# First four x blocks transposed by TensorE, x loads one at a time, constants last; Wo loads spread over three heads and one Wo tile begun in the last head

## The diff under test

There are four things. (1) SyncE loads the identity first, then x blocks 0 to 2, each issued after the one before has landed, and the other constants after them; ScalarE and VectorE no longer wait for the constants at the start. The layer norm's second half (reciprocal and XN) of a block is moved behind the statistics of the next block, and XN has four buffers in place of two. (2) Blocks 0 to 3 are transposed by TensorE (pe_turn: 16 transposes into PSUM) and copied to XT by ScalarE (act_turn); blocks 4 to 15 by the DMA as before. The V units are reordered: the first group of blocks 0 to 3, then pairs, then the second group of the last four blocks. The four loads of WvB wait for one XN block each, and those of Wq wait until block 15 is transposed. (3) The eight half tiles of Wo 0 to 3 are issued three, three and two in heads 12, 13 and 14; w0 and w1 are loaded in the O projection, behind Wo 11, and w2 behind Wo 15. ScalarE's act_abs and TensorE's pe_gsum for w0 and w1 move to later tiles of the O projection. (4) Heads 0 to 13 of Wo tile 2 are multiplied within head 15, two heads behind each of its last seven logits pieces.

```diff
...
@@ -67,8 +69,10 @@
 def proj_units():
 
     units = []
-    for b in range(16):
-        units += [("V", 0, b), ("V", 1, b)]
+    units += [("V", 0, b) for b in range(4)]
+    for b in range(4, 16):
+        units += [("V", 1, b - 4), ("V", 0, b)]
+    units += [("V", 1, b) for b in range(12, 16)]
     for cc in range(16):
         units += [("Q", cc, 0), ("Q", cc, 1)]
     units += [("K", 0, t) for t in range(4)]
@@ -109,6 +113,8 @@
             put += 1
         if n == 9 and h < NH - 1:
             out.append(("A", 0, 0))
+        if n >= 5 and h == NH - 1:
+            out.append(("O", 2 * (n - 5), 2 * (n - 5) + 2))
     return out
 
 
@@ -173,7 +179,8 @@
     XT.append(at("XT_oth", 16 * TQ, BF16, HO + 64 * KB))
     Qb = at("Qb", 16 * TQ, BF16, HO + 96 * KB)
     Xf = [at("Xf%d" % i, D, F32, HO + 96 * KB + 8 * KB * i) for i in range(3)]
-    XN = [at("XN%d" % i, D, BF16, HO + 120 * KB + 4 * KB * i) for i in range(2)]
+    XN = [at("XN%d" % i, D, BF16, [HO + 120 * KB, HO + 124 * KB, C2, C2 + 4 * KB][i])
+          for i in range(4)]
     KT = [at("KT%d" % i, T, BF16, C2 + 4 * KB * i) for i in range(2)]
     V.append(at("V2", 16 * 512, BF16, RW))
     Pb = [at("P%d" % i, 1280 + 256 * i, BF16,
...
@@ -212,6 +219,18 @@
         return w[j % 4][:, k:k + 128]
 
 
+    def pe_turn(e, b):
+
+        e.wait_ge(S["xn_done"], b + 1)
+        if b >= 2:
+            e.wait_ge(S["xt_ev"], 2 * b - 2)
+        for x in range(2):
+            ps = bank(2 * (b % 2) + x).bitcast(BF16)
+            for c in range(8):
+                k = (8 * x + c) * 128
+                ii = e.transpose(ps[:, c * 128:(c + 1) * 128], XN[b][:, k:k + 128], ident[:, :])
+            ii.then_inc(S["tp_mm"], 1)
+
     def pe_unit(e, n, c0, c1):
         kind, a, b = UNITS[n]
         bk = 4 + n % 2
@@ -219,7 +238,10 @@
             e.wait_ge(S["pu_ev"], n - 1)
         if kind == "V":
             if a < 2:
-                e.wait_ge(S["xt_st%d" % (b % 2)], 16 * (b // 2 + 1))
+                if b < NTP:
+                    e.wait_ge(S["xt_ev"], 2 * b + 2)
+                else:
+                    e.wait_ge(S["xt_st%d" % (b % 4)], 16 * ((b - NTP) // 4 + 1))
             elif b == 0:
                 e.wait_ge(S["wv%d_ld" % a], 16 if a == 2 else 16 * PARTS_WV)
             wv = WvB if a == 1 else WvA
@@ -312,7 +334,13 @@
         return ii
 
     def pe_prog(e):
+        e.wait_ge(S["ident_ld"], 16)
+        pe_turn(e, 0)
         for n in range(FILLS[0][0]):
+            if n == 32:
+                e.wait_ge(S["cst"], 64)
+            if n + 1 < NTP:
+                pe_turn(e, n + 1)
             pe_unit(e, n, 0, 16)
         for h in range(NH):
             for kind, i, k in head_items(h):
@@ -322,6 +350,12 @@
                     pe_unit(e, FILLS[h][0] + i, 8 * k, 8 * k + 8)
                 elif kind == "A":
                     pe_pv(e, h, 0, 0, 8)
+                elif kind == "O":
+                    if i == 0:
+                        e.wait_ge(S["wo_ld2"], 16 * PARTS_WO)
+                        e.wait_ge(S["o_ev"], 28)
+                    for half in range(2):
+                        pe_oproj(e, 2, half, i, k)
                 else:
                     pe_pv(e, h - 1, 1, 8 * i, 8 * i + 8)
         e.wait_ge(S["o_ev"], 30)
@@ -331,7 +365,7 @@
                 pe_pv(e, 15, 1, 0, 16)
                 e.wait_ge(S["ex_done"], 12 * NH)
             for half in range(2):
-                pe_oproj(e, dd, half, 0, 15)
+                pe_oproj(e, dd, half, 14 if dd == 2 else 0, 15)
         pe_pv(e, 15, 0, 0, 8)
         e.wait_ge(S["o_ev"], 32)
         for dd in range(16):
@@ -340,9 +374,9 @@
                 e.wait_ge(S["om_ev"], 2 * (dd - 3) + 2)
             for half in range(2):
                 pe_oproj(e, dd, half, 15 if dd < 3 else 0, 16).then_inc(S["om_mm"], 1)
-            if dd == 4:
+            if dd == 10:
                 pe_gsum(e, 0)
-            if dd == 8:
+            if dd == 13:
                 pe_gsum(e, 1)
         for j in range(NGU):
             e.wait_ge(S["qt_done"], j + 1)
@@ -409,7 +443,16 @@
 
     def act_std(e, b):
         e.wait_ge(S["ln_var"], b + 1)
-        e.activation(sm[b % 2][:, 3:4], sm[b % 2][:, 2:3], AF.Sqrt).then_inc(S["ln_std"], 1)
+        e.activation(sm[b % 2][:, 3:4], sm[b % 2][:, 1:2], AF.Sqrt, bias=sm[3][:, 0:1]).then_inc(
+            S["ln_std"], 1)
+
+    def act_turn(e, b):
+        for x in range(2):
+            e.wait_ge(S["tp_mm"], 2 * b + x + 1)
+            dst = XT[b % 2][:, 8 * x * TQ:8 * (x + 1) * TQ].rearrange("p (k s) -> p k s", k=8)
+            src = bank(2 * (b % 2) + x).bitcast(BF16).rearrange("p (k s) -> p k s", k=8)
+            e.activation(dst[:, :, (b // 2) * 128:(b // 2) * 128 + 128], src, AF.Copy).then_inc(
+                S["xt_ev"], 1)
 
     def act_exp(e, h, i, k):
         n = place(h, i)
@@ -440,8 +483,7 @@
                          bias=bias[:, 48 + dd:49 + dd]).then_inc(S["om_ev"], 1)
 
     def act_abs(e, j):
-        first = 16 * PARTS_W if j % 4 < 2 else 16
-        e.wait_ge(S["w_ld%d" % (j % 4)], first + 16 * (j // 4))
+        e.wait_ge(S["w_ld%d" % (j % 4)], 16 * (j // 4 + 1))
         if j >= 2:
             e.wait_ge(S["qt_done"], j - 1)
             e.wait_ge(S["g_mm"], j - 1)
@@ -464,16 +506,19 @@
                      AF.Square).then_inc(S["sq_done"], 1)
 
     def act_prog(e):
-        e.wait_ge(S["cst"], 80)
+        act_std(e, 0)
+        act_std(e, 1)
+        act_turn(e, 0)
+        for n in range(32):
+            if n < 3:
+                act_std(e, n + 2)
+                act_turn(e, n + 1)
+            elif n % 2 and n < 25:
+                act_std(e, (n + 7) // 2)
+            act_unit(e, n)
+        e.wait_ge(S["cst"], 64)
         e.activation(bqs[:, :], bias[:, 0:16], AF.Copy, scale=-SCL).then_inc(S["misc"], 1)
         e.wait_ge(S["misc"], 1)
-        for b in range(4):
-            act_std(e, b)
-        for b in range(16):
-            act_unit(e, 2 * b)
-            act_unit(e, 2 * b + 1)
-            if b + 4 < 16:
-                act_std(e, b + 4)
         for n in range(32, FILLS[0][0]):
             act_unit(e, n)
         for h in range(NH):
@@ -485,14 +530,15 @@
                         act_unit(e, FILLS[h][0] + i)
                 elif kind == "A":
                     act_o(e, h, 0)
-                elif i:
+                elif kind == "B" and i:
                     act_o(e, h - 1, 1)
         act_o(e, 15, 1)
         act_o(e, 15, 0)
-        act_abs(e, 0)
         for dd in range(16):
             act_om(e, dd)
-            if dd == 3:
+            if dd == 7:
+                act_abs(e, 0)
+            if dd == 10:
                 act_abs(e, 1)
         for j in range(NGU):
             if j:
@@ -533,13 +579,17 @@
         own(e, ii)
         if b >= 2:
             e.wait_ge(S["xn_done"], b - 1)
-        own(e, e.bn_aggr(m[:, 0:2], s[:, :]))
-        e.tensor_scalar(m[:, 2:3], m[:, 1:2], EPS_LN, None, AL.add).then_inc(S["ln_var"], 1)
+        e.bn_aggr(m[:, 0:2], s[:, :]).then_inc(S["ln_var"], 1)
+
+    def dve_xn(e, b):
+        xf, m = Xf[b % 3], sm[b % 2]
         e.wait_ge(S["ln_std"], b + 1)
         own(e, e.reciprocal(m[:, 6:7], m[:, 3:4]))
-        if b >= 2:
-            e.wait_ge(S["xt_st%d" % (b % 2)], 16 * (b // 2))
-        e.tensor_scalar(XN[b % 2][:, :], xf[:, :], m[:, 0:1], m[:, 6:7], AL.subtract,
+        if NTP <= b - 4:
+            e.wait_ge(S["xt_st%d" % (b % 4)], 16 * ((b - 4 - NTP) // 4 + 1))
+        elif b >= 4:
+            e.wait_ge(S["tp_mm"], 2 * (b - 4) + 2)
+        e.tensor_scalar(XN[b % 4][:, :], xf[:, :], m[:, 0:1], m[:, 6:7], AL.subtract,
                         AL.mult).then_inc(S["xn_done"], 1)
 
     def dve_min(e, h, i, k):
@@ -627,9 +677,12 @@
     def dve_prog(e):
         own(e, e.memset(eps[:, 0:1], EPS_RMS))
         dve_at["eps"] = chain[0]
-        e.wait_ge(S["cst"], 80)
+        own(e, e.memset(sm[3][:, 0:1], EPS_LN))
         for b in range(16):
             dve_ln(e, b)
+            if b:
+                dve_xn(e, b - 1)
+        dve_xn(e, 15)
         for h in range(NH):
             for kind, i, k in head_items(h):
                 if kind == "S":
@@ -674,10 +727,6 @@
         e.dma_start(out=Wo[dd % 12][:, qs], in_=wo_d[dd][:, qs]).then_inc(
             S["wo_ld%d" % (dd % 12)], 16)
 
-    def pool_w_part(e, j, q):
-        qs = slice(q * 1024, (q + 1) * 1024)
-        e.dma_start(out=w[j % 4][:, qs], in_=wf_d[j][:, qs]).then_inc(S["w_ld%d" % (j % 4)], 16)
-
     def pool_w(e, j):
         if j >= 4:
             e.wait_ge(S["gu_mm"] if j - 4 < NGU else S["dn_mm"],
@@ -694,7 +743,9 @@
         for q in range(4):
             pool_wv(e, WvA, 0, q, "wvA_ld%d" % q)
         for q in range(4):
+            e.wait_ge(S["xn_done"], q + 1)
             pool_wv(e, WvB, 1, q, "wvB_ld%d" % q)
+        e.wait_ge(S["xt_st3"], 16 * 3)
         for cc in range(16):
             if cc == 10:
                 e.wait_ge(S["pu_mm"], 32)
@@ -717,18 +768,10 @@
```

(41 more changed lines are left out.)

## The computation

```python
def _L0_attn_ref(x, Wq, bq, Wk, bk, Wv, bv, Wo, bo):      # x: (4, 2048, 2048)
    q = (x @ Wq + bq).reshape(b, h, t, dh)
    k = (x @ Wk + bk).reshape(b, t, h, dh).transpose(0, 2, 3, 1)
    v = (x @ Wv + bv).reshape(b, t, h, dh).transpose(0, 2, 1, 3)
    logits = jnp.einsum('bhtd,bhds->bhts', q, k) * scale
    weights = jax.nn.softmax(logits + mask, axis=-1)      # causal mask
    out = jnp.einsum('bhts,bhsd->bhtd', weights, v)
    return out.transpose(0, 2, 1, 3).reshape(b, t, h * dh) @ Wo + bo

def _L0_ffn_ref(x, w_gate_up, w_proj):                    # hidden size 8192
    gu = jnp.einsum('bsd,hd->bsh', x, ternary_quant(w_gate_up))   # groups of 64
    gate, up = jnp.split(gu, 2, axis=-1)
    hn = rms_norm(silu(gate) * up)
    return jnp.einsum('bsh,dh->bsd', hn, ternary_quant(w_proj))

xn = _layernorm(x)
x = x + _L0_attn_ref(xn, ...) + _L0_ffn_ref(xn, ...)
```

## Baseline

| | before |
|---|---|
| time, median | 2492.76 us |
| the profiled execution's own time | 2482.23 us |
| its span (slowest core, core 0) | 2480.5 us |
| spans of the eight cores | 2468.8 to 2480.5 us |
| TensorE (PE) busy | 2353.9 us, 95% |
| VectorE (DVE) busy | 1206.0 us, 49% |
| ScalarE (ACT) busy | 836.8 us, 34% |
| mean granted TensorE clock, core 0 | 0.987 |
| share of PE in the chain that ended last | 90% |

### One profiled run, no edit

The page is one execution under the profiler, slowest core; times in us unless marked ns, Lnnn a source line. Parts: engine busy times, 40 slices in busy tenths (PEclk is TensorE's granted clock), DMA queues, the critical chain, the costliest instruction groups (busy, mean ns, idle before and its releaser), DMA issues.

```text
span 2480.5 us, 31057 instructions; the slowest of 8 cores (2468.8 to 2480.5 us)
## 1 busy us (share of the span) xinstructions
PE 2353.9 (95%) x11712; PEld 1145.3 (46%) x11712; DVE 1206.0 (49%) x1539; ACT 836.8 (34%) x1047; POOL 100.0 (4%) x187
## 2 busy tenths in 40 slices
PE   0999999989997899999999999999999999999998
PEld 0444444434443344554455555544555445555554
DVE  1630055645565222555555555555555565555554
ACT  0111255545554313333333333333333322222220
POOL 1000000000000200000000000000000000000000
PEclk9999999999998899999999999999999999999999
DMA  9946244675587952333333333333333355555551
GB/s 193 245 91 111 36 80 84 99 112 92 92 119 111 150 135 60 69 68 63 64 64 66 68 68 68 68 64 63 63 66 69 69 123 119 119 119 119 119 119 54
DMA packets 223730, 233.20 MB, mean 94 GB/s; under 512 B 189536, under 2 KB 189792, under 8 KB 209376
## 3 DMA queue, kind: packets, MB, share of 16 engines
q0 software_dynamic: 26352, 134.23, 32.8%
q1 hardware_dynamic: 197232, 96.98, 17.5%
HBM read 302.22 MB, written 16.78 MB: 129 GB/s over the span
## 4 chain that ended last, share of the span: by engine, by line
PE 90%; DMA 5%; DVE 2%; issue 2%; ACT 1%; SPq 0%; DVEq 0%; ACTq 0%; POOLq 0%
PE PS L359 36%; PE PS L380 18%; PE PS L230 8%; PE PS L245 7%; PE PS L298 7%; PE PS L309 5%; PE PS L237 4%; PE PS L285 2%; PE PS L264 2%; DMA PTB<-P 1%; DMA XT_own<-XN 1%; PE PS L304 1%; DMA PTA<-P 1%; DMA Xf<-x_p 1%; DVE sm L553 1%
## 5 line engine op out<-in xcount | busy, mean ns | idle before, releaser
L359 PE MATMUL PS<-XT_own,w 128*128 128x512 bf16 x4096 | 894.7, 379 | 0.0
L359 PEld LDWEIGHTS PS<-XT_own,w 128*128 128x128 bf16 x4096 | 400.8, 98 | 483.1
L448 ACT ACTIVATE a<-w 128x4096 bf16<-128x4096 bf16 x96 | 346.6, 3611 | 331.0 <-DMA w<-wf_p 320.1
L380 PE MATMUL PS<-Hb,w 128*128 128x512 bf16 x2048 | 448.1, 379 | 1.8 <-DVE Hb L607 1.8
L607 DVE TENSOR_TENSOR Hb<-silu,PS 128x512 bf16<-128x512 bf16 x128 | 87.5, 684 | 528.1 <-ACT silu L456 528.1
L553 DVE TENSOR_REDUCE sm<-PS 128x1 f32<-128x1024 f32 (+1 forms) x192 | 183.3, 955 | 330.2 <-PE PS L269 194.0
L380 PEld LDWEIGHTS PS<-Hb,w 128*128 128x128 bf16 x2048 | 200.6, 98 | 238.0 <-issue 3.3
L456 ACT ACTIVATE silu<-PS 128x512 bf16<-128x512 f32 x128 | 76.5, 597 | 551.9 <-PE PS L359 551.9
L595 DVE SCALAR_TENSOR_TENSOR w<-w,sc 128x1024 uint32<-128x1024 uint32 x192 | 225.9, 1218 | 0.0
L597 DVE TENSOR_TENSOR w<-w,a 128x4096 bf16<-128x4096 bf16 x96 | 220.1, 2293 | 10.7 <-DVE w L595 0.9
L423 ACT ACTIVATE P<-PS,sm 128x1024 bf16<-128x1024 f32 (+1 forms) x192 | 171.8, 895 | 146.5 <-DVE sm L553 117.1
(11 more groups left out here) (67 smaller groups left out, 1346.8 us busy)
## 6 DMA issues: line engine op xcount, KB each, us to landing
w<-wf_p POOLq DMA_DIRECT2D x94, 1024.0 KB, 9.4
Xf<-x_p SPq DMA_DIRECT2D x16, 1024.0 KB, 6.8
Wq<-wq_p POOLq DMA_DIRECT2D x16, 512.0 KB, 10.4
Wk<-wk_p POOLq DMA_DIRECT2D x16, 512.0 KB, 6.8
Wo<-wo_p POOLq DMA_DIRECT2D x32, 256.0 KB, 11.9
accd<-ev SPq DMA_DIRECT2D x16, 512.0 KB, 4.9
act<-accd SPq DMA_DIRECT2D x16, 512.0 KB, 6.3
xr<-x_t SPq DMA_DIRECT2D x16, 512.0 KB, 7.3
```

Source lines behind the costliest of these rows:

```text
L359: ii = e.matmul(bank(bk + u), w_stat(j, u, c), XT[0][:, k:k + 512], start=(c == 0), stop=(c == 15))
L380: ii = e.matmul(bank(bk + half), w_stat(j, u, c), Hb[:, k * TQ + half * 512:k * TQ + half * 512 + 512], start=(k == 0), stop=(k == 63))
L448: e.activation(a2[j % 2][:, :], w[j % 4][:, :], AF.Abs, scale=2.0).then_inc(S["abs_done"], 1)
```

## On the chip

Run time went down by 1.6%.

The changed kernel takes 2451.81 us (median), against 2492.76 us before: a ratio of 0.9836, with an interval of 0.9807 to 0.9864. That is 1.6%, some 41 us; the profiled execution took 2448.2 us (span 2446.6 us) against 2482.23 us, 34 us less. Of four executions of each kernel one of the changed kernel (2572.45 us) and two of the kernel before (over 2880 us) fell in a slower state of the chip, and the ratio is that of the others: 2448.20 to 2452.90 us against 2490.23 and 2492.76 us. The predicted time was 2439 us in a range of 2421 to 2462 us. The time lies in the range and on the forecast side, but the gain is three quarters of the 54 us forecast, and it does not pass the 2% to which the prediction gave 0.57.

What follows compares the result with a forecast made beforehand. The prediction took only the first transposed x block to bound the kernel's start. Gains of 32 (first stage), 12 (heads 12 to 14) and 10 us (O projection) summed to 54 us, giving 2439 us, range 2421 to 2462 us.

Steps and rivals of the forecast that it cites:

- the third, 10 us: O projection: tile 2's matmuls moved into head 15's idle time and the eviction wait gone, about 10 us gained.
- 32 us for the first stage: Start and V stage: first x block's DMA transpose off the path, stage ending near 148 us, not 180, 32 us gained.
- 12 us for heads 12 to 14: Heads 12 to 14: TensorE's waits for P's transposes, 10.2 and 14.7 us, fall to 5 us or so, about 12 gained.
- That the first DMA transpose bounds the start and leaves the path: Kernel start: only the first transposed x block bounds it; the change takes its 35.6 us DMA transpose off the path.
- the four first units, the PE transposes and their copies run at the loads' pace, to about 47 us: V stage: blocks 0 to 3 are worked as x arrives, to about 47 us; the 28 units left take 100 us.
- The landing of x3: First stage: x blocks come one at a time, some 7 to 8 us apart, with x0 some 10 us earlier.
- TensorE's first matmul: V stage: the first matmul comes at about 20 us, against 64.95 us before.
- That half as many bytes of weights shorten the waits for P's transposes in heads 12 to 14: Heads 12 to 14: half the weight bytes in the DMA queues bring both waits to 5 us or so, about 12 gained.
- That 28 of Wo tile 2's matmuls go into idle time of head 15: O projection: 28 of tile 2's 30 matmuls, some 7 us of 8.46, move into idle time of head 15.
- That the 3.2 us wait for ScalarE's eviction goes: O projection: the 3.2 us wait for ScalarE's eviction goes, as act_abs no longer stands in front of it.
- The moved loads of w0 and w1 cost nothing there: O projection: the moved w0 and w1 have some 60 us to land, so nothing is lost.
- The rival, starvation in the V and Q stages with 2510 us: V and Q stages: TensorE starves behind slow DMA transposes and Wq after block 15, about 2510 us; no chance of its own.

## Review

### Why the prediction was right in its direction and too large in its size

The forecast was 2439 us, 54 us below the kernel before; the time fell by 41 us. Two terms of the sum were much too large (the third, 10 us, measured 6.8). The first is 32 us for the first stage (22.6 measured): it took the first four V units to end at the loads' pace, near 47 us, when at 47.2 us the layer norm of block 3 had only just ended, and the fifth unit began at 56.2 us. The second is 12 us for heads 12 to 14 (90.4 us before, 89.2 after): it took pieces of the chain of waits for idle time of TensorE, which waited there for P's transposes only 2.8 us in the mean of eight cores.

The main cause of the gain is the first stage. Before, TensorE's first V matmul came at 64.95 us because the DMA transpose of the first x block took 35.6 us in full DMA queues; after, it comes at 34.7 us, and the first Q matmul comes at 154.9 us instead of 177.4 (means over eight cores), 22.6 of the 31.1 us by which the mean span fell. Two parts of the change have to act together for that. With blocks 0 to 3 transposed by the DMA again, the first Q matmul came at 187.1 us and the whole gain was gone (0.9995 of the time before). With the loads of the second Wv tile and of Wq not held back, it came at 173.5 us and the kernel took 0.9943. With the constants first again it came at 158.9 us, and the time (0.9862) can't be told from the changed kernel's.

Point by point:

- **That the first DMA transpose bounds the start and leaves the path: right.** The chain of waits shows the 35.58 us piece before and none of it after. That TensorE's transposes are needed, and not only freer queues, is shown by the run with the DMA's transposes put back: there the first V matmul came at 49.9 us and not at 34.8, SyncE took 21.8 us to issue block 1's transpose, and the stage was 9.7 us longer than before the change. A part of that loss may be the new order of the V units and of SyncE's queue, which stayed in.
- **The first stage was forecast at 148 us, a gain of 32: too large by some 9 us.** What failed is the step that "the four first units, the PE transposes and their copies run at the loads' pace, to about 47 us". The landing of x3 was forecast well (three loads at 7 to 8 us behind x0 give 34.5 to 37.5 us; its statistics started at 35.7), in part by luck, as x0 came 4 us earlier than forecast (9.2 us) and x1 11.8 us behind it. TensorE's first matmul was forecast at about 20 us; its first transpose came at 25.4 us on the core shown, and the fifth unit started at 56.2 us. Two things lie between the landing of x3 and that. XN of block 3 was ready 11.5 us after its block had landed, since VectorE makes it only behind the next block's statistics; and TensorE turns block 3 before it multiplies block 2, so two units still stood behind that: 9.0 us from XN of block 3 to the fifth unit, and 8.2 to 9.4 us in the kernels with the weights not held back, with XN behind its own statistics, with the constants first and with x at once. Yet the order of VectorE alone is not what has to be mended: with XN directly behind its own statistics the first Q matmul came only 2.1 us earlier, while the Wv loads that XN releases and the load of x3 came earlier too and x2 and x3 landed 3.2 and 3.7 us later. With three x blocks loaded at once the stage ended 0.4 us later. As far as these runs go, the full DMA queues set the pace up to the landing of x3, and TensorE's own order sets the 9 us behind XN of block 3. In that order TensorE waits 3.68 us on the core shown, until 48.3 us, for XN of block 3, while block 2 stands in XT since 42.8 us, where ScalarE's copy ended (ScalarE's timeline, same core):

```profile
40.83 1.94 ACT L454 ACTIVATE XT_own<-PS 128x1024 bf16<-128x1024 bf16 x2 [1.06 <-PE PS L231]
```

  Block 2's unit took 5.30 us behind that wait, its successor 3.62: the granted clock was 0.5 (the lower of TensorE's two levels) from 49.5 to 52.9 us. Multiplying block 2 before turning block 3 might save some 3 us here (an estimate from the 3.68 us wait and a unit's 3.45 us); it was not tried. From the fifth unit on TensorE needs its 28 x 3.45 = 97 us, the distance of its units, and 2 us of waits.
- **That half as many bytes of weights shorten the waits for P's transposes in heads 12 to 14, worth about 12 us: wrong, the largest miss.** From the first Q matmul to head 15 it took 1.6 us less, and heads 12 to 14 took 1.2 us less (90.4 to 89.2, from VectorE's first reduction of head 12 to that of head 15). The step that failed took pieces of the chain of waits, 10.2 and 14.7 us, for idle time of TensorE. In those pieces TensorE was busy 9.8 and 9.7 us, with fill units, logits and products with V. What it waited for PTA is told by the waits of TensorE, 690 to 794 us, of the kernel before on the slowest core:

```profile
PE PS L285 <- DMA PTA<-P: 5.8, 2, 5.1
PE PS L264 <- ACT KT L407: 4.8, 2, 2.6
PE PS L264 <- ACT P L423: 3.3, 4, 1.1
```

  That is 5.8 us for PTA in all (us in total, times, longest), on another core, core 7, 2.5 us, and over the eight cores 1.5 to 5.8, in the mean 2.8 us. Of this wait no more than that was to be had. Head 13 lasted 36.7 us on the core shown and 33.3 us in the mean of eight; after the change the mean is 32.8. On core 7 after the change, the waits from 674 to 767 us, heads 12 to 14 with the edges of the heads beside them, are:

```profile
PE PS L286 <- ACT KT L441: 7.9, 3, 2.6
PE PS L286 <- ACT P L466: 5.7, 4, 3.2
PE PS L307 <- DMA PTA<-P: 0.4, 1, 0.4
```

  The wait for PTA is gone (0.3 us in the mean of eight cores), but the logits' wait for ScalarE's exponentials (ACT P) has grown, from 3.6 to 5.6 us in the mean of eight cores, so a part came back. The longest of these, 3.2 us at 719.85 us, follows a transpose of P in the chain of waits (7.1 us of issue, 2.3 us to landing, then the exponential, then the logits). That the transposes still pace head 13 is read from this one chain and was not tried by itself.
- **That 28 of Wo tile 2's matmuls go into idle time of head 15, worth some 7 us: about 3 us.** The matmuls did run in idle time, but at their old place they had covered the wait for the last transposes of P. Now TensorE waits there for PTB, 1.0 to 4.3 us on the eight cores, 2.8 in the mean. Without the move the stretch from head 15's first logits to Wo tile 0 took 39.1 us (37.9 before the change), with it 35.8 in the changed kernel and 34.7 to 38.9 in the runs that left it in place, so the size is uncertain by a few us.
- **That the 3.2 us wait for ScalarE's eviction goes: right, a little more.** The wait fell from 3.21 to 0.43 us, and the O projection from Wo tile 0 to the first gate-up matmul from 115.0 to 110.3 us. Most of the 1.9 us beyond the wait itself is the clock: behind that wait the granted clock was 0.5 from 852.6 to 856.0 us, and the 64 matmuls there took 15.66 us, 0.245 us each; in the changed kernel, with no such drop, the 256 behind the eviction took 55.41 us, 0.216 us each. The moved loads of w0 and w1 cost nothing there, as forecast: in the changed kernel this stretch is within 0.2 us the same on all cores.
- **The rival, starvation in the V and Q stages with 2510 us, did not come.** TensorE waited 1.4 us in all for the DMA transposes of blocks 4 to 15 on core 7, and Q began without a wait behind V. But it was near: with the DMA also transposing blocks 0 to 3 TensorE starved on these four (fifth unit at 90.0 us), though not behind them, and the kernel was no faster than before.

The sum forecast was 32 + 12 + 10 = 54 us; over eight cores it was 22.6 + 1.6 + 6.8 = 31 us of mean span, and 41 us by the timed ratio. The profiles do not show where those two differ; the profiled executions, 34 us apart, lie within the ratio's interval. The 41 us rest on 2490.23 and 2492.76 us for the kernel before; in the 15 executions of it that the experiments' ratios use it took 2482.73 to 2491.51 us, median 2487.24, and against that the gain would be some 36 us.

### What to carry to other kernels

Where a DMA transpose stands beside bulk loads at the start, moving it to TensorE and holding the loads back may each need the other: the whole change gained 22.6 us in its first stage, and 3.9 us or nothing was left with one of the two undone. Price such a pair as one. A long piece in the chain of waits need not be idle time of the engine that bounds the kernel (24.9 us of pieces here, 5.7 us of waiting); read that engine's own waits for the stretch, on more than the slowest core. Before work is moved out of a place "into idle time", ask which wait it covers there.

### What the runs showed of the hardware

A DMA transpose of one x block (128 x 2048 bf16) took 4.4 to 5.2 us to landing in the changed kernel, by the median over its first 110 us, but 35.6 us beside the loads of weights in the kernel before; with only Wv's loads and x beside it, the issue of one alone held SyncE's queue for 21.8 us. While the first transposes ran among the loads, from 20 to 60 us, the DMA engines were full (share 1.05 to 1.12) at 142 GB/s; with TensorE doing these transposes they were full (0.99 to 1.01) at 198 to 235 GB/s. So in these runs a slow transpose also cost the loads next to it.

Block 3 of x (1 MB) was issued at 25.35 us in the changed kernel and its statistics began at 35.49, 10 us later; with the loads of the second Wv tile and six Wq tiles standing on the other queue it took 27.2 us. The Trainium skill, page "DMA: Bandwidth & Descriptors", section "Queues, rings and completion order", says that each DMA engine takes turns between the queues that have work for it, packet by packet; the trace agrees in so far as loads that SyncE issues are slowed by those on GpSimd's queue, here from 10 to 27 us.
